# A third gathered column on TensorE and edge products made one part ahead, in the max passes of a graph network

### What is the reference?

```python
def _egnn_conv(x, src, dst, edge_attr, W_msg, W_edge, W_root, b):
    msg = x[src] @ W_msg + edge_attr @ W_edge
    agg = jax.ops.segment_max(msg, dst, num_segments=x.shape[0])
    agg = jnp.where(jnp.isneginf(agg), 0.0, agg)
    return agg + x @ W_root + b
...
c1 = leaky_relu(_egnn_conv(X, src, dst, edge_attr, W1_msg, W1_edge, W1_root, b1))
c2 = leaky_relu(_egnn_conv(c1, src, dst, edge_attr, W2_msg, W2_edge, W2_root, b2))
```

### What was edited?

PESET lists the parts of a round whose last column TensorE makes. It goes from parts 0 and 2 to parts 0, 1 and 2. The constants derived from it follow: three TensorE columns per round instead of two, 44 GpSimd gathers instead of 45. Two sets of one-hot matrices, source rows and accumulators serve the three columns in turn, so parts 2 and 0 (of the next round) use the same set. In TensorE's queue the edge products of part c + 1 now stand ahead of the column matmuls in part c, where those of part c stood; the first part's products are issued before the loop.

```diff
-PESET = (0, 2)
+PESET = (0, 1, 2)
...
                 def products(c, i, b, u, col):
-                    edge_products(k, c, i, b, u)
+                    if u == U:
+                        to = (i, b + 1) if b + 1 < PARTS else (i + 1, 0)
+                        edge_products(k, c + 1, *to, LASTU if isinstance(to[0], int) and to[0] == CLOOPS else U)
                     gather_columns(k, *ahead(i, b))
+                edge_products(k, 0, 0, 0, U)
                 chunks(pe, products)
                 chain_tails(k)
```

### What did one profiled run look like?

The page is one execution under the profiler, slowest core; times in us unless marked ns, Lnnn a source line. Parts: engine busy times, 40 slices in busy tenths (PEclk is TensorE's granted clock), DMA queues, the critical chain, the costliest instruction groups (busy, mean ns, idle before and its releaser), DMA issues.

```text
span 10573.4 us, 222228 instructions
## 1 busy us (share of the span) xinstructions
PE 7458.6 (71%) x52427; PEld 5091.3 (48%) x52427; DVE 6480.1 (61%) x14239; ACT 2021.0 (19%) x3206; POOL 6674.4 (63%) x6473
## 2 busy tenths in 40 slices
PE   4999999997666666666666665666666666666662
PEld 4999999995533333333333333433333333333331
DVE  7999999994555555555555554455555555555554
ACT  5777777774400000000000000100000000000000
POOL 3333333331177777777777777777777777777777
PEclk7999999998577887887887887687887887887886
DMA  1000000001033333333333333333333333333332
GB/s 39 12 12 12 13 13 13 13 12 42 27 100 98 98 98 98 98 98 98 98 99 98 97 99 88 83 99 99 97 99 98 97 100 98 97 99 99 98 98 79
DMA packets 523482, 796.56 MB, mean 75 GB/s; under 512 B 234378, under 2 KB 350416, under 8 KB 523040
## 3 DMA queue, kind: packets, MB, share of 16 engines
q0 software_dynamic: 206016, 319.42, 15.1%
q10 hardware_dynamic: 91808, 310.46, 7.6%
q1 hardware_dynamic: 225594, 165.98, 5.9%
HBM read 468.82 MB, written 327.92 MB: 75 GB/s over the span
## 4 chain that ended last, share of the span: by engine, by line
POOL 52%; PE 25%; issue 19%; DVE 2%; DMA 1%; ACT 1%; POOLq 0%; DVEq 0%; ACTq 0%; SPq 0%
POOL lower L693 52%; PE psum L956 15%; PE psum L947 7%; PE psum L916 1%; PE psum L910 1%; DMA lower<-states,lidx 0%; PE psum L1000 0%; DMA arena<-in_dst 0%; PE psum L1001 0%; POOL lower L702 0%; PE psum L964 0%; PE psum L963 0%; POOLq L691 0%; DVE XA L1123 0%; DVE lower L1240 0%
## 5 line engine op out<-in xcount | busy, mean ns | idle before, releaser
L693 POOL DMA_INDIRECT lower<-table,idx x5864 | 5601.1, 955 | 2173.4 <-issue 1803.0
L1369 DVE TENSOR_TENSOR lower<-lower,psum 128x384 f32<-128x384 f32 x1564 | 773.0, 549 | 3133.5 <-DMA lower<-table,idx 2925.2
L1048 PE MATMUL psum<-arena,work 125*128 125x384 bf16 x9600 | 1857.9, 362 | 1164.6 <-DVE work L1339 1164.6
L1048 PE MATMUL psum<-arena,lower 125*128 125x384 bf16 x5760 | 1235.9, 387 | 1383.4 <-DVE lower L1339 1383.4
L1048 PEld LDWEIGHTS psum<-arena,work 125*128 125x128 bf16 x9600 | 1018.8, 107 | 2033.9 <-DVE work L1339 1219.3
L1377 DVE SCALAR_TENSOR_TENSOR lower<-lower,mask 128x96 f32<-128x96 f32 x5728 | 1837.2, 321 | 204.8 <-DVE lower L1377 1.0
L1048 PEld LDWEIGHTS psum<-arena,lower 125*128 125x128 bf16 x5760 | 645.1, 114 | 2003.4 <-DVE lower L1339 1440.1
L792 ACT ACTIVATE mask<-same 128x12 f32 (+1 forms) x522 | 70.8, 206 | 7264.0 <-DVE carry L1381 7207.9
L682 POOL DMA_INDIRECT sums_dram<-total,sidx x123 | 302.8, 2462 | 1461.3 <-ACT total L784 1447.0
L1240 DVE TENSOR_TENSOR lower<-ramp_p,arena 128x4096 bf16<-128x4096 bf16 x492 | 1126.4, 2289 | 62.3 <-PE psum L947 41.5
L1029 PE MATMUL psum<-We,lower 128*128 128x384 f32 x3124 | 1062.3, 490 | 79.7 <-DVE lower L1369 71.2
(11 more groups left out here) (220 smaller groups left out, 4462.8 us busy)
## 6 DMA issues: line engine op xcount, KB each, us to landing
states<-lower ACTq DMA_DIRECT2D x520, 576.0 KB, 2.9
lower<-table SPq DMA_DIRECT2D x8320, 0.4 KB
lower<-table ACTq DMA_DIRECT2D x8320, 0.4 KB
lower<-in_ea_main SPq DMA_DIRECT2D x520, 192.0 KB, 2.4
lower<-table,idx POOLq DMA_INDIRECT x5864
srcbc<-in_src_pe SPq DMA_DIRECT2D x256, 62.5 KB
XA<-in_x SPq DMA_DIRECT2D x10, 840.0 KB
idx<-in_src SPq DMA_DIRECT2D x520, 6.0 KB
```

The source lines that it names most:

```text
L693: pool.indirect_dma_start(out=gbuf[b][:, n, :], out_offset=None, in_=table[:, :], in_offset=bass.IndirectOffsetOnAxis(ap=idx[b][:, n:n + 1 ...
L1048: last = nc.tensor.matmul(to, one_hot[e][j][:, r, :], of, start=g == 0 and m == 0, stop=g == PG - 1 and m == 2)
L1369: tt(rows, rows, bank[b % 2 * QG + q][:, 0:n * D], ALU.add).then_inc(s_qadd[k], 1)
```

### How long did it take before?

| | |
|---|---|
| time, median of 3 runs | 10578.16 us (10577.83 to 10580.59) |
| profiled execution | 10575.18 us, span 10573.4 us |
| TensorE matmuls busy | 7458.6 us, 71% |
| VectorE busy | 6480.1 us, 61% |
| GpSimd busy | 6674.4 us, 63% |
| GpSimd's table gathers | 5864, busy 5601.1 us |
| chain that ended last | GpSimd 52%, TensorE 25%, issue 19% |

### Faster or slower?

Change in run time: -1.3%.

The changed kernel takes 10443.49 us (median of 4 runs, 10438.37 to 10447.43), the kernel before in the same session 10577.99 us: 134.5 us less, a ratio of 0.9872 with a 95% interval of [0.9855, 0.9889].

What follows compares the result with a forecast made beforehand. GpSimd's gathers were taken to bound both max passes, the other engines staying under a round of about 55.5 us. Saving 161 us less 32 us of stretched gathers gave about 129 us gain: 10450 us predicted, between 10425 and 10520.

Steps and rivals of the forecast that it cites:

- The main cause: Both max passes: GpSimd sets the pace, waiting for no engine; 45 gathers make the round of about 56 us.
- The worth of a gather: Both max passes: one gather costs 1.26 us; one fewer in 64 rounds of each pass, 128 in all, saves 161 us.
- What comes back: GpSimd's gathers around each added column stretch by 0.2 to 0.3 us: 128 x 0.25 = 32 us lost.
- the forecast's sum: Both max passes: 161 us saved by fewer gathers, less 32 us of stretched ones, a gain of about 129 us.
- The reason given: GpSimd's gathers: while VectorE writes one-hot matrices, a gather takes 1.18 us and not 0.95.
- TensorE's budget: TensorE per round: 3 x 12.3 + 16.2 = 53 us without idle gaps, barely fitting under about 55.5 us.
- the danger: TensorE's clock falls in every column, needing 61 us per round; time about 11200 us; slower overall put at 0.07.
- VectorE's share: VectorE per round: busy 29.7 us; one more column adds five one-hots of 0.49 us and small steps, some 5 us.
- absorb any unevenness: TensorE's queue: columns made two parts ahead and edge products one absorb the unevenness of three columns in a row.

### Why was the prediction right, and where it was wrong?

The forecast was 10450 us between 10425 and 10520, against 10443.49 us measured.

**The main cause.** GpSimd sets the pace of both max passes, and it has 128 gathers less (5736, not 5864). It gathers behind its own issue time in both kernels, 1588 and 1589 columns in the same 2000 us, and the group of gathers accounts for 135.6 of the 136.8 us between the spans. With one gather per round left out and nothing made in its place the kernel took 10407.84 us; with the edge products moved and no third column it took 10579.79 us, as before. The gain is that of the gathers, and the move gives none of its own.

**The worth of a gather.** It was put at 128 x 1.26 = 161 us. Leaving the gathers out gave 171.1 us. In the trace 128 x (0.94 + 0.307) = 159.6 us are the gathers' own length and issue, and 10.0 us came from the others being stretched less (67.3 us against 77.3 us). This step holds for the gather that is left out; what the others do belongs to the next step.

**What comes back.** It was put at 128 x 0.25 = 32 us, as gathers stretched while VectorE writes one-hot matrices. That such a stretch takes back a part of the gain is borne out, but the size was too high. Against the kernel before, the time of all gathers beyond 0.94 us each rose from 77.3 us to 99.8 us, 22.5 us or 0.18 us for each of the 128 added columns. 159.6 - 22.5 = 137.1 us is then the gain, and 134.5 us were measured; the forecast's sum gave 129 us. It is true that the changed kernel takes 35.7 us more than the one with the gather left out and no column made, near the 32 us, but this is in part chance. Leaving the gather out also shifted how the 256 old sets of one-hot matrices fall among the gathers, and they cost 29.3 us there where they cost 39.2 us in the kernel before.

The reason given was too broad as well. With every one-hot matrix written twice, VectorE wrote 4.19 us a set instead of 2.11, and the kernel took 10447.35 us, 3.9 us more, where a charge by writing time asks for some 68. At most one gather a set is stretched much, one that starts within about a microsecond of the set's first write, whatever follows. It isn't TensorE's column either: with 3 matmuls of part 1's 75 left the time was 10440.49 us, and the gathers took 97.7 us in all beyond 0.94 us each, against 99.8 us. What exactly holds that one gather is open. The two short VectorE steps right ahead of a set, `four_u` and `four_b`, were not doubled with the writes, and remain a candidate.

The Trainium skill, page "SBUF — State Buffer", section "Who interferes with whom", says that a VectorE instruction with two SBUF inputs contends with a GpSimd instruction that reads SBUF. The traces agree only in part: in the changed kernel a gather that lay for more than half of its time beside one-hot writes, and beside nothing else of VectorE, took 1.07 us on average against the usual 0.94 us, but one beside the chain's maxima, which also read two SBUF operands, took 0.95 us, and the second half of a doubled set stretched next to nothing. Here the measurement decides: what costs lies at the start of a set, not in its length.

**TensorE's budget.** The prediction gave TensorE 53 us of a 55.5 us round, and named as the danger that it would need 61 us should its clock fall in every column. Both numbers rest on a misread row of the timeline of the kernel before. Its 4.04 us of edge products were taken for one part; the row says x12, and a part has three products of two matmuls each, six. It was the products of two parts that ran one behind the other. A part costs 2.1 us, as the timeline of the changed kernel shows (start us, us, what, count):

```profile
5025.39 14.01 PE L1048 MATMUL psum<-arena,work 125*128 125x384 bf16 x75 [3.03 <-DVE work L1342]
...
5039.24 2.10 PE L1029 MATMUL psum<-We,lower 128*128 128x384 f32 x6
5041.18 7.48 PE L1048 MATMUL psum<-arena,lower 125*128 125x384 bf16 x45
...
5048.49 5.04 PE L1048 MATMUL psum<-arena,one_hot 125*128 125x384 bf16 x30
```

The first column, right after 3.03 us of idleness, took 14.01 us; the second, with work ahead of it, 7.48 + 5.04 = 12.5 us. So a column with the clock up costs what was said (12.3 us). But the round holds 47.8 us of work and not 53. And three columns of 15.1 us, as before the change, make 3 x 15.1 + 4 x 2.1 = 53.7 us, under 55.4, not 61. The margin is thin if the products too run at the lower clock: in the kernel with the move alone they took 2.8 us a part, which gives 56.5 us. No run had all columns slow in a full round, so that danger stays untested. VectorE's share was put at some 5 us more a round, and was 3.5 us (33.1 us against 29.6).

The clock did rise, from a mean of 0.80 to 0.93 of 2.4 GHz, as TensorE's idle time fell from 696 to 276 us of 2000 and the idle gaps ahead of its columns from about 10 us to 6 us and less. The gaps ahead of columns don't tell it alone: with the edge products moved and no third column they were 4 to 6 us too, TensorE idled 591 us of 2000, and the clock was 0.82. When 72 of part 1's matmuls were taken away the clock fell from 0.93 to 0.83, with no effect on the time.

That agrees with the Trainium skill, page "TensorE: Matmul & The Clock Gate", section "What's actually happening": the throttled state is the default, and activity releases it.

**The danger that was missed.** The prediction took it that columns made two parts ahead and products one part ahead absorb any unevenness, and looked for trouble in busy time. With the third column alone, the products at their old place, the kernel took 10822.85 us, 244 us more than before, though TensorE, VectorE and GpSimd all had idle time. The cause is a ring of waits that leaves GpSimd out: one-hots, column, edge products behind it, add and chain, then SyncE's load of source rows, which waits for VectorE because two of the three columns share that buffer, the row fetches of part 3 behind it in SyncE's queue, part 3's chain, one-hots again, 58.7 us a round. VectorE's lag behind the gathers (the end of part 3's chain less the end of part 3's last gather) grew from 16 to 40 us within ten rounds, stayed near 37 us, and GpSimd waited for buffers.

Either link, taken out, opens the ring: with the products moved ahead 10443.49 us; with a buffer of its own for the third column's source rows, and the products at their old place, 10443.72 us. So the early products are needed beside the third column only because the source rows are shared. Half of the ring is still there in the changed kernel: SyncE waits 462.1 us of 2000 for `four_b`, the VectorE step after which the source rows have been read, and part 3 ends 14.4 us after its last gather instead of 8.8. That costs nothing, since some 37 us are to be had.

### What carries over to other kernels?

When work is moved off the engine that sets the pace, adding up busy time shows only that it can fit. Also follow each shared buffer and each in-order queue once around the loop: a load that now waits for a later step drags everything behind it in its queue along, and the ring that closes may take longer than any engine's work (58.7 us here, where the busiest engine needs 55.4). The sign in a trace is a lag that grows from round to round until the buffers are used up; look at late rounds, not at the first ones. And check the count in a timeline row (x12) against the program before taking its time for one unit of work.

### What did the runs show of the hardware?

Indirect gathers take 0.94 us plus 0.307 us of issue with a regularity that left no gap over 0.4 us between the gathers of a pass in the changed kernel. The stretch that goes with VectorE's one-hot step falls on at most a single gather (1.1 to 1.2 us), and hardly grew when the writes went on twice as long (0.16 us a set, then 0.17).
